# Splitting the patch embedding of a small vision tower into rounded parts and remainders, with the class token on column groups

## What was changed

Five of the six chunks of the embedding input, with their weight rows, are rounded to float32r on ScalarE (xw_hi); the remainder is computed on VectorE (xw_lo), and each chunk is three float32r products. Chunk 0 stays one float32 product. Chunks 0 to 3 go through all tiles, 4 and 5 tile by tile. The class token's value row and key row are computed together on four column groups from 32 copies of its transposed row, and one transpose turns both. The first norm is one instruction on VectorE in place of a shift there and an activation on ScalarE. The load of the position table comes after all chunks. The calls of all engines are put in a new order, here to the end of the projections.

```diff
-BY_TILE = 3
+BY_TILE = 2
...
+        (xw_hi,), (qr,) = share([("xw_hi", [P, FC - 1, TOK + C], F32)], [("qr", [P, 2, B, R, N], F32)])
+        (xw_lo,), (pT, oT, g2q) = share(
+            [("xw_lo", [P, FC - 1, TOK + C], F32)],
...
-        yT_cls = sb("yT_cls", [P, CC, 1])
+        yT_cls = sb("yT_cls", [P, CC, QR])
...
 def values(t):  (class token, t == 0)
                     for c in range(CC):
-                        last = nc.tensor.matmul(bank[6][0:1, 0:C], yT_cls[:, c, :], wv_sb[:, c, :],
-                                                start=c == 0, stop=c == CC - 1)
+                        for q in range(P // QR):
+                            last = nc.tensor.matmul(bank[6][q * QR:(q + 1) * QR, 0:P], yT_cls[:, c, :],
+                                                    wvk_sb[:, q // 2, c, q % 2 * P:(q % 2 + 1) * P],
+                                                    start=c == 0, stop=c == CC - 1)
...
+            def transpose_class():
+                pe.wait_ge(h_ready, 2)
+                pe.wait_ge(v_ready, 1)
+                nc.tensor.transpose(bank[1][:, 0:P], v_sb[:, 0, 0:P], eyef[:, :]).then_inc(kc_psum, 1)
...
 def embed(t, chunks):
                 for c in chunks:
-                    pe.wait_ge(ld_x[c], 16)
-                    last = nc.tensor.matmul(bank[t - 1][:, 0:C], xw_sb[:, c, tcols(t)],
-                                            xw_sb[:, c, TOK:TOK + C], start=c == 0, stop=c == FC - 1)
+                    if c == 0:
+                        pe.wait_ge(ld_x[0], 16)
+                        nc.tensor.matmul(bank[t - 1][:, 0:C], xw_sb[:, 0, tcols(t)], xw_sb[:, 0, TOK:TOK + C],
+                                         start=True, stop=False)
+                        continue
+                    hi, lo = (v[:, c - 1, :].bitcast(F32R) for v in (xw_hi, xw_lo))
+                    pe.wait_ge(x_hi_ready, c)
+                    for i, (x, w) in enumerate(three((hi, lo), (hi, lo))):
+                        if i == 1:
+                            pe.wait_ge(x_lo_ready, c)
+                        last = nc.tensor.matmul(bank[t - 1][:, 0:C], x[:, tcols(t)], w[:, TOK:TOK + C],
+                                                start=False, stop=c == FC - 1 and i == 2)
...
 order on TensorE
+            for t in PATCH:
+                embed(t, range(FC - BY_TILE, FC))
             pe.wait_ge(ld_eyef, 16)
             transpose_y(0)
-            for t in range(1, 4):
-                embed(t, range(FC - BY_TILE, FC))
-            embed(4, range(FC - BY_TILE, FC - 2))
             transpose_y(1)
-            embed(4, range(FC - 2, FC))
-            transpose_y(2)
             pe.wait_ge(ld_wvk, 16)
             values(0)
-            pe.wait_ge(h_ready, 2)
-            for j in range(2):
-                for c in range(CC):
-                    last = nc.tensor.matmul(bank[1][:, j:j + 1], wk_sb[:, c, j, :],
-                                            yT_cls[:, c, :], start=c == 0, stop=c == CC - 1)
-            last.then_inc(kc_psum, 1)
-            transpose_y(3)
             values(1)
+            transpose_y(2)
+            transpose_class()
             project(0)
...
 VectorE
+            def rest_of_input(c):
+                dve.wait_ge(x_hi_ready, c)
+                nc.vector.tensor_tensor(xw_lo[:, c - 1, :].bitcast(F32R), xw_sb[:, c, :], xw_hi[:, c - 1, :],
+                                        ALU.subtract).then_inc(x_lo_ready, 1)
...
+            def norm1(t):
...
+                nc.vector.tensor_scalar(y_sb[0:n, t % 2, :], h_sb[0:n, t, :], stats[0:n, t, 0, 6:7],
+                                        rstd[0:n, t, 0, 1:2], ALU.subtract, ALU.mult).then_inc(y_ready, 1)
...
-            mean_shift(0)
+            rest_of_input(1)
+            norm1(0)
+            rest_of_input(2)
+            rest_of_input(3)
+            rest_of_input(4)
+            rest_of_input(5)
             add_pos(1)
             variance(1)
             add_pos(2)
-            spread(2)
-            mean_shift(1)
+            norm1(1)
             variance(2)
             add_pos(3)
-            spread(3)
-            mean_shift(2)
+            copy_yT_lo(1)
+            norm1(2)
             variance(3)
             add_pos(4)
-            copy_yT_lo(1)
-            mean_shift(3)
-            spread(4)
-            variance(4)
             copy_yT_lo(2)
-            mean_shift(4)
-            copy_yT_lo(3)
+            variance(4)
+            dve.wait_ge(kc_psum, 1)
+            nc.vector.tensor_copy(vT[:, :, :], bank[1][:, 0:2 * QR:QR].unsqueeze(2).broadcast_to([P, 2, P]))\
+                .then_inc(vT_ready, 1)
+            norm1(3)
             dve.wait_ge(ld_tab, 16)
-            copy_yT_lo(4)
             rotate(0)
...
 ScalarE
+            def round_input(c):
+                act.wait_ge(ld_x[c], 16)
+                nc.scalar.copy(xw_hi[:, c - 1, :].bitcast(F32R), xw_sb[:, c, :]).then_inc(x_hi_ready, 1)
```

More of the change, by code:

```diff
@@ L99, in build @@
             [("sc", [P, TILES, PAIRS * GK], F32), ("ex", [P, TILES, PAIRS * GK], F32)])
+        (xw_hi,), (qr,) = share([("xw_hi", [P, FC - 1, TOK + C], F32)], [("qr", [P, 2, B, R, N], F32)])
+        (xw_lo,), (pT, oT, g2q) = share(
+            [("xw_lo", [P, FC - 1, TOK + C], F32)],
+            [("pT", [KROWS, 2, PAIRS * P], F32), ("oT", [P, 2, 2, R, P], F32), ("g2q", [P, 2, INNER], BF16)])
         (yT_lo,), (g2T,) = share([("yT_lo", [P, CC, TOK], F32)], [("g2T", [P, 2, IC, P], BF16)])
@@ L166, in build @@
         ld_copies = sem("ld_copies")
+        x_hi_ready, x_lo_ready = sem("x_hi_ready"), sem("x_lo_ready")
         ld_wvk, ld_wo, ld_gate, ld_up, ld_down = (sem(n) for n in (
@@ L179, in build @@
         var_ready, rstd_ready, y_ready = sem("var_ready"), sem("rstd_ready"), sem("y_ready")
-        shift_ready, posb_ready = sem("shift_ready"), sem("posb_ready")
+        posb_ready = sem("posb_ready")
         yT_psum, yT_ready, yT_lo_ready = sem("yT_psum"), sem("yT_ready"), sem("yT_lo_ready")
@@ L185, in build @@
         kc_psum, kc_copied = sem("kc_psum"), sem("kc_copied")
-        vT_psum, vT_ready = sem("vT_psum"), sem("vT_ready")
+        vT_ready = sem("vT_ready")
         proj_psum, proj_read, roped = sem("proj_psum"), sem("proj_read"), sem("roped")
@@ L240, in _ @@
                 sp.dma_start(xw_sb[:, c, :], xw[c]).then_inc(ld_x[c], 16)
-                if c == 2:
-                    sp.dma_start(pw_sb[:, :, :], pw).then_inc(ld_pw, 16)
+            sp.dma_start(pw_sb[:, :, :], pw).then_inc(ld_pw, 16)
             sp.dma_start(wvk_sb[:, :, :, :], wvk).then_inc(ld_wvk, 16)
@@ L254, in _ @@
                 sp.wait_ge(v_ready, t + 1)
-                dst = v_dram[TOK:TOK + 1, :] if t == 0 else v_dram[(t - 1) * P:t * P, :]
-                sp.dma_start(dst, v_sb[0:rows(t), t, :]).then_inc(v_stored, 16)
+                if t == 0:
+                    sp.dma_start(v_dram[TOK:TOK + 1, :].rearrange("a (h n) -> (a h) n", n=P),
+                                 v_sb[0:2 * QR:QR, 0, 0:P]).then_inc(v_stored, 16)
+                else:
+                    sp.dma_start(v_dram[(t - 1) * P:t * P, :], v_sb[:, t, :]).then_inc(v_stored, 16)
             sp.wait_ge(vb_zero, 1)
@@ L512, in _ @@
                     embed(t, (c,))
+            for t in PATCH:
+                embed(t, range(FC - BY_TILE, FC))
             pe.wait_ge(ld_eyef, 16)
             transpose_y(0)
-            for t in range(1, 4):
-                embed(t, range(FC - BY_TILE, FC))
-            embed(4, range(FC - BY_TILE, FC - 2))
             transpose_y(1)
-            embed(4, range(FC - 2, FC))
-            transpose_y(2)
             pe.wait_ge(ld_wvk, 16)
             values(0)
-            pe.wait_ge(h_ready, 2)
-            for j in range(2):
-                for c in range(CC):
-                    last = nc.tensor.matmul(bank[1][:, j:j + 1], wk_sb[:, c, j, :],
-                                            yT_cls[:, c, :], start=c == 0, stop=c == CC - 1)
-            last.then_inc(kc_psum, 1)
-            transpose_y(3)
             values(1)
+            transpose_y(2)
+            transpose_class()
             project(0)
-            transpose_y(4)
-            values(2)
             pe.wait_ge(ld_wq[0], 16)
             project(1)
+            transpose_y(3)
+            values(2)
             project(2)
-            values(3)
-            values(4)
+            transpose_y(4)
             pe.wait_ge(ld_wq[1], 16)
             project(3)
+            values(3)
             project(4)
[L542 to L546, removed]
+            values(4)
             project(5)
@@ L550, in _ @@
             project(6)
-            attend_out(0, (vT_ready, 1))
             scores(1)
+            attend_out(0, (v_ready, TILES))
             scores(2)
+            project(7)
             pe.wait_ge(abs_done, 3)
@@ L557, in _ @@
                 .then_inc(tot_psum, 1)
-            project(7)
+            transpose_probs(1, (v_ready, TILES + 1))
             project(8)
```

(181 more changed lines are left out.)

4 lines of the change are left out of this document (removed).

## What the kernel has to compute

```python
p = patches(x)                                  # (32, 16, 768)
h = einsum('bnf,of->bno', p, W) + b + pos_emb   # 768 -> 256, float32
h = concatenate([cls_tok, h], axis=1)           # (32, 17, 256)
y = layernorm(h)
q, k, v = y @ Wq, y @ Wk, y @ Wv                # 256 -> 1024, 256, 256
h = h + causal_attention(rope(q), rope(k), v) @ Wo
h = h + bitlinear_ffn(layernorm(h))             # 256 -> 1024 -> 256
```

## Baseline

| what | value |
|---|---|
| median of three runs | 91.65 us |
| profiled execution, its own time | 91.88 us |
| span of the profiled execution | 90.0 us |
| TensorE matmul busy | 80.1 us, 89% |
| VectorE busy | 62.5 us, 69% |
| ScalarE busy | 61.7 us, 69% |
| GpSimd busy | 46.7 us, 52% |
| chain that ended last, shares | PE 43%, DVE 23%, issue 13%, POOL 10%, ACT 7% |

### One profiled run, no edit

One profiled execution on the slowest core, in us unless ns is written; L12 is line 12 of the kernel. 1 busy time (PEld: TensorE's weight loads), 2 busy tenths in 40 slices (PEclk: granted clock), 3 DMA queues, 4 the chain that ended last, 5 costly groups with the idle time before them and its releaser, 6 DMA issues.

```text
span 90.0 us, 2259 instructions
## 1 busy us (share of the span) xinstructions
PE 80.1 (89%) x849; PEld 65.4 (73%) x849; DVE 62.5 (69%) x178; ACT 61.7 (69%) x101; POOL 46.7 (52%) x64
## 2 busy tenths in 40 slices
PE   5999999999999999989999996999999697973920
PEld 5978787579999998989779883567878482632710
DVE  1210039751899999799408999898998978999720
ACT  2302075556479999798999969999799257695900
POOL 7936984959819991767933055320223404127200
PEclk9999999999999999999999999999999999999997
DMA  2999999999530303340000000000000000031212
GB/s 33 340 312 395 419 423 427 415 419 422 203 115 23 122 10 72 88 93 7 0 0 0 7 0 0 0 7 0 0 7 0 0 0 4 4 76 41 22 44 73
DMA packets 5983, 10.40 MB, mean 116 GB/s; under 512 B 2867, under 2 KB 4180, under 8 KB 5460
## 3 DMA queue, kind: packets, MB, share of 16 engines
q1 hardware_dynamic: 5690, 10.05, 31.1%
q10 hardware_dynamic: 282, 0.20, 0.8%
HBM read 9.17 MB, written 1.08 MB: 114 GB/s over the span
## 4 chain that ended last, share of the span: by engine, by line
PE 43%; DVE 23%; issue 13%; POOL 10%; ACT 7%; POOLq 0%; DVEq 0%; ACTq 0%
PE bank L502 9%; PE bank L400 8%; DVE rs L655 5%; PE bank L444 4%; PE bank L509 4%; DVE rc L655 4%; PE bank L382 4%; PE bank L335 3%; POOL g2q L1255 3%; PE bank L364 3%; PE bank L493 2%; POOL sc L1218 2%; PE bank L292 2%; ACT rc L1059 2%; POOL rstd L1194 2%
## 5 line engine op out<-in xcount | busy, mean ns | idle before, releaser
L1194 POOL TENSOR_TENSOR rstd<-rstd,mhalf 128x2 f32<-128x2 f32 (+2 forms) x10 | 6.5, 650 | 16.3 <-DVE rstd L717 12.7
L400 PE MATMUL bank<-wo_sb,oT 128*128 128x256 f32 x64 | 14.8, 383 | 0.1
L400 PEld LDWEIGHTS bank<-wo_sb,oT 128*128 128x128 f32 x64 | 11.8, 190 | 1.9 <-issue 0.3
L502 PE MATMUL bank<-xw_sb 128*128 128x256 f32 x48 | 12.4, 418 | 0.0
L502 PEld LDWEIGHTS bank<-xw_sb 128*128 128x128 f32 x48 | 10.0, 214 | 1.5
L1210 POOL TENSOR_TENSOR qr<-rc,rs 128x256 f32<-128x256 f32 x8 | 7.2, 896 | 4.1 <-DVE rs L655 4.1
L1255 POOL TENSOR_SCALAR g2q<-rc 128x512 bf16<-128x512 f32 x6 | 3.8, 628 | 6.2 <-ACT rc L1059 6.0
L655 DVE TENSOR_TENSOR rs<-bank,tab_sb 128x512 f32<-128x512 f32 x10 | 6.8, 679 | 0.0
L655 DVE TENSOR_TENSOR rc<-bank,tab_sb 128x512 f32<-128x512 f32 x10 | 6.7, 670 | 0.0
L975 ACT COPY kb<-kr 32x544 f32<-32x544 f32 x8 | 5.3, 663 | 2.0 <-DVE kr L876 1.9
L335 PE MATMUL bank<-yT_hi,wq_hi 128*128 128x256 f32 x32 | 6.5, 284 | 0.0
(11 more groups left out here) (156 smaller groups left out, 209.1 us busy)
## 6 DMA issues: line engine op xcount, KB each, us to landing
xw_sb<-in_xw SPq DMA_DIRECT2D x6, 384.0 KB, 5.6
wq_sb<-in_wq SPq DMA_DIRECT2D x2, 512.0 KB, 8.7
raw_gate<-in_w_gate SPq DMA_DIRECT2D x1, 1024.0 KB, 10.2
raw_up<-in_w_up SPq DMA_DIRECT2D x1, 1024.0 KB, 12.2
raw_down<-in_w_down SPq DMA_DIRECT2D x1, 1024.0 KB, 14.2
wo_sb<-in_wo SPq DMA_DIRECT2D x1, 1024.0 KB, 16.1
wvk_sb<-in_wvk SPq DMA_DIRECT2D x1, 512.0 KB, 7.7
v_scratch<-v_sb SPq DMA_DIRECT2D x4, 128.0 KB
```

What stands on the lines that cost most here:

```text
L400: last = nc.tensor.matmul(bank[7][:, 0:C], oT[:, t % 2, k // R, k % R, :], wo_sb[:, k // R, k % R, :], start=k == 0, stop=k == 2 * R - 1)
L502: last = nc.tensor.matmul(bank[t - 1][:, 0:C], xw_sb[:, c, tcols(t)], xw_sb[:, c, TOK:TOK + C], start=c == 0, stop=c == FC - 1)
L1194: nc.gpsimd.tensor_tensor(rstd[0:n, t, i, 1 + i:2 + 2 * i], rstd[0:n, t, i, 0:1 + i], mhalf[0:n, 0:1 + i], ALU.pow).then_inc(done, 1)
```

## Forecast, written ahead of the run

TensorE was to bound the embedding, then VectorE the tiles, then both almost without gaps to 42 us. Savings of 2.1 us (embedding) and 1.0 us (class token), nearly all of about 2.9 us reaching the end: 88.7 us, between 87.3 and 90.3.

## Timing with the edit

The edit cost 2.3% of the run time.

The changed kernel took 93.76 us (93.60 to 96.22) against 91.67 us for the kernel before in the same rounds: a ratio of 1.0228 (1.0204 to 1.0252), so 2.1 us slower. Ratios here leave out disturbed executions and so need not be the quotient of the medians.

A forecast was written before the change was run, and what follows sets the result against it.

The forecast's parts named there:

- what is added stands mostly where there was room: Embedding phase: the added roundings and remainders fit on ScalarE and VectorE, nearly idle until 12 us.
- about 2 us a tile: After the embedding VectorE is the limit: position, statistics, norm and remainder of four tiles, about 2 us each.
- The strongest way to the other side: Late remainders and VectorE's load hold tiles back; first rotation no earlier, 1.2 us on top: about 92.5 us; slower 0.09.
- The embedding's 2.1 us: TensorE's embedding: twenty products, each 0.104 us cheaper as three float32r matmuls (0.354 us) than as float32 (0.458 us).
- keep the pace: Embedding: VectorE's remainder, about 1.1 us, takes less than TensorE's 1.42 us per chunk, so TensorE keeps pace; end at 14 us.
- Long after the chunks have landed: Embedding before the change: its last matmul on TensorE ends at 17.17 us, long after the input chunks have landed.
- The class token: Two chain pieces of 0.95 and 0.98 us become sixteen narrow records and one transpose, estimated 0.9 us: 1.0 us saved.
- The lead of 2.9 us at the rotations: Projection about 17.5 us, first rotation about 19.5 us; TensorE and VectorE then nearly gapless to 42 us; nearly all reaches the end.

## Review

### Why the prediction was wrong

The prediction was 88.7 us, from 2.1 us of embedding products and 1.0 us of class-token work saved on TensorE and nearly all of 2.9 us reaching the end. It came out 2.1 us slower. The main cause: the norm, moved to VectorE, ran into GpSimd instructions that were going on at the same time and was held until they ended. In the changed kernel it took 2.93, 1.34 and 1.35 us in the first three tiles, and 0.41 us where no long instruction of GpSimd was running. With four waits added that only make GpSimd start its own work behind the norms, and the same instructions on VectorE, the ratio to the kernel before went from 1.0228 (1.033 on the chip of that run) to 0.9953; with the norm put back on ScalarE it was 1.0009.

The step that failed is "what is added stands mostly where there was room: ScalarE and VectorE were nearly idle until 12 us", and behind it the price of "about 2 us a tile" for VectorE, norm included. Both look at VectorE alone; GpSimd, which runs beside it, has no term in the forecast. VectorE was idle until 12 us, but GpSimd was not: it zeroes a buffer for 3.5 us there, and after that it makes remainders of 1.3 us each. GpSimd's row of the slices in the page before, two rows below VectorE's, is 30% to over 90% busy in each of the first six. What the forecast put at nothing measured 2.5 us for the class token's norm (2.93 in place of 0.41 us) and 0.9 us for each of the next two.

The Trainium skill, "SBUF — State Buffer", section "Who interferes with whom", says that VectorE and GpSimd share one pair of memory ports, held exclusively for a whole instruction: a tensor_scalar may need the pair, and with two inputs in memory an instruction contends with GpSimd's reads, though not with an instruction of GpSimd that only writes. The traces agree on these three points. The norm, a tensor_scalar, was held 2.93 us by a zeroing that only writes. A remainder, with two inputs in memory, took 0.96 us beside that same zeroing. And a key rotation with two inputs took 1.45 us beside a GpSimd remainder that reads, and 0.41 us without one. One overlap doesn't fit a lock held for every whole instruction: a norm beside GpSimd's inverse deviation of 128 x 1 was not held (0.41 us).

Where the held norm cost time:

- Class token's norm. It stood in VectorE's order between the first and the second remainder of the embedding, so the wait behind the zeroing delayed the second remainder from 8.69 us, when its rounded chunk was there, to 9.66 us, and with it the embedding. Nothing used that norm before 16.46 us. With this one call moved behind the last remainder the second remainder started at 8.67 us, the ratio was 1.0072 and the first scores started 0.9 us earlier. With float32 products, where no remainder stands behind it, a wait of 3.57 us there cost nothing that the trace shows.
- Norms of tiles 1 and 2. They lie on the way from the embedding to the first projection; with the first three norms freed, the first rotation started at 21.55 us in place of 23.32. What these two cost by themselves was not measured: with float32 products the norm on VectorE, held in the same two places, and the norm on ScalarE can't be told apart (ratios 1.0034 and 1.0058).
- Key rotation and norm of tile 4. They hit the remainders of Wq. When only three norms were freed, a rotation of 1.52 us and a norm of 1.35 us took 1.0 us of the 1.8 us back, and the ratio stayed at 1.0154, no better than with the class token's norm alone moved; with a fourth wait, that of GpSimd for the norm of tile 4, it fell to 0.9953.

The strongest way to the other side had the right direction and half of the mechanism: "the remainders come late and VectorE, which now has five of them and the norms, holds the tiles back", at 92.5 us. It put this down to the amount of work. The same work without the collisions is 0.5% faster than the kernel before.

The collisions don't explain all of the distance to 88.7 us; without them the kernel still takes 91.31 us. Of the terms of the sum, two more were off and one was right.

- The embedding's 2.1 us. The price of a product was right: three times 0.118 us, as they start 0.12 us apart in the changed kernel. A remainder was priced safely too (1.1 us forecast, 0.94 measured). But TensorE did not keep the pace. In the changed kernel ScalarE waited 4.4 us in all for chunks to land before it could round them, the last rounding began at 10.85 us, and every chunk passes through a rounding of 0.83 us and a remainder of 0.94 us before its second product. "Long after the chunks have landed" was wrong for the time at which three products want them. The embedding was put at 14 us; it ended at 16.53, with the four waits at 15.61, with the norm on ScalarE at 15.21, and in two profiles with float32 products in one row, with no stop for the transposes, at 14.77 and 16.02. The kernel before ended it at 17.17 us, with such stops. So the cheaper products don't show in the time at which the embedding ends.
- The class token. The sixteen narrow records took 0.64 us and the transpose 0.27, as estimated (0.9 us, before 1.93). But with the norm on ScalarE and float32 products, where this and the new order are all that is left of the change, the ratio was 1.0058: the 1.0 us did not reach the end.
- The lead of 2.9 us at the rotations. The forecast let nearly all of it reach the end, with TensorE and VectorE alone to follow. It doesn't say how the 2.9 us come from its terms: TensorE was to save 3.1 us, while a first rotation at 19.5 us in place of 23.21, less 1.2 us of tiles' work behind it, gives 2.5. With the four waits the first rotation started 1.4 us before that of the kernel before (21.69 against 23.12 us) and the first rotation of a query ended 1.1 us before (25.39 against 26.49). But the first scores also need GpSimd, which combines each rotated query. It worked on its last two remainders of Wq until 26.70 us and took the first combination right behind them (its record starts at 26.67), no earlier than the kernel before (26.57). From there eight combinations, almost without a gap, took 7.1 us (7.0 before). So the lead was gone before the first combination, and it wasn't VectorE's tiles' work that took it: VectorE itself waited 0.70 us for GpSimd there. The first scores started at 33.85 us in place of 34.09; in the kernel before, TensorE had other products to finish first. With the norm on ScalarE it is the same: the query's rotation ended at 25.58 us, GpSimd's last remainder of Wq at 27.08, and the first combination began there. This is read from the traces; no run took those remainders out of the way. The kernel before, for comparison (start us, us, engine, line, operation):

```profile
26.57 1.12 POOL L1210 TENSOR_TENSOR qr<-rc,rs 128x256 f32<-128x256 f32 x1 [2.00 <-DVE rs L655]
...
32.78 0.75 POOL L1210 TENSOR_TENSOR qr<-rs,rc 128x256 f32<-128x256 f32 x1
...
34.09 2.17 PE L352 MATMUL bank<-kb,qr 128*64 128x68 f32 x64
```

### What to carry to other kernels

Before an instruction is moved to VectorE, read GpSimd's row in the same slices, and for each pair that will overlap ask whether both can run: a norm of 0.4 us became one of 2.9 us behind a zeroing that nobody was waiting for. If an off-path instruction of GpSimd blocks one on the path, let GpSimd wait: four such waits took the ratio from 1.0228 to 0.9953. Free all the collisions in a row, since more than half of the time won by the first three was lost at the next two. Then look at what GpSimd itself must still do: its work is only put off, and here it was what the lead of the rotations ran into. And when a cheap instruction whose result is needed late stands in an in-order engine ahead of one that is needed now, move it back: that alone took the ratio from 1.0228 to 1.0072.

### What the runs showed of the hardware

- A norm of a single row is held too: 2.93 and 3.57 us on one partition, beside a zeroing of 98 partitions.
- GpSimd's inverse deviation of 128 x 1 held nothing: it ran from 22.75 to 23.36 us in the changed kernel, and the norm that began at 22.92 ended at 23.33. Why it is let through was not tried.
- The loss goes in both directions. The sum of the position table on GpSimd (two inputs in memory, 128 x 256) took 2.22 us beside the back-to-back remainders of the changed kernel and 0.73 to 0.75 us in the runs where they left it room.
- A float32 product of 128 x 256 ran at 10.58/24 = 0.441 us in an unbroken row, so three float32r products (0.354 us) are only a fifth cheaper, before any rounding is paid for. In a second profile the same row took 11.82 us: it was slower at the start, by 8 us TensorE had begun 12 records in place of 18, with a granted clock of 1.00 in both. Why isn't shown.
